# Node phase of a two-layer graph kernel: bias folded into centred weights, both powers in one call, finals split 2:2

### Which function is being tuned?

```python
def _layernorm(x, axis=-1, eps=1e-05):
    m = jnp.mean(x, axis=axis, keepdims=True)
    v = jnp.var(x, axis=axis, keepdims=True)
    return (x - m) / jnp.sqrt(v + eps)
...
    # layer 1, for all 100000 nodes of 256 features
    x_r = m @ Wskip.T + bskip                    # m = x @ W_n2m.T
    beta = jax.nn.sigmoid(jnp.concatenate([out, x_r, out - x_r], axis=-1) @ Wbeta.T)
    out = beta * x_r + (1.0 - beta) * out
    return out @ W_m2n.T
    edge_index = jnp.stack([src, dst])
    x = _layernorm(x + _L0_gnn_ref(x, edge_index, edge_attr_2, ...), axis=-1)
    x = _layernorm(x + _L1_gnn_ref(x, edge_attr_64, edge_index, ...), axis=-1)
```

### Which lines change?

The bias row goes into the weights: since the transposed rows, normalised, sum to zero over the features, a mean that is taken off each weight column and a share of the bias that is put on it, with 1.0 added to every transposed element by the copy out of PSUM, give the same sum as the bias product, which goes. Both powers of a step, that of the newest group's first variance and that of the second variance four groups back, are one GpSimd call over 8 columns a partition. The finals are two row blocks on GpSimd and two on ScalarE, and the square root of D goes into the second variance. The squares are written to a tile of their own, no longer to the output tile. The store's lag is 6, not 7. Stage lists that the diff doesn't show stay as they were, among them ScalarE's.

```diff
+                for k in range(KD):
+                    t.matmul(banks[:, 7, 0:D + 1], mean_m[:], w_node[:, k, :], start=k == 0, stop=False)
+                done(t.matmul(banks[:, 7, 0:D + 1], mean_1[:], brow[:, 1, :], start=False, stop=True))
...
+                for k in range(KD):
+                    link(v.tensor_tensor(w_node[:, k, :], w_node[:, k, :], banks[:, 7, 0:D + 1], ALU.add))
...
-            var1 = SS("node_var1", [P, 2, G])
-            rstd1 = SS("node_rstd1", [P, 2, G])
+            var = SS("node_var", [P, 2, 2, G])
+            rstd = SS("node_rstd", [P, 2, 2, G])
...
-            var2 = SS("node_var2", [P, 2, G])
-            rstd2 = SS("node_rstd2", [P, 2, G])
-            last_factor = SS("node_scale", [P, 2, 1])
-            power = SS("node_power", [P, G])
+            squared = SS("node_squared", [P, G, D])
+            power = SS("node_power", [P, 2, G])
...
+            LATE = 4
...
-                pipeline(sp, NGA, (load, 0), (store, 7), m=CH, slow=[(keep, 4)])
+                pipeline(sp, NGA, (load, 0), (store, 6), m=CH, slow=[(keep, 4)])
...
-                    sem_wait(dve, rstd1_ready, c)
+                    sem_wait(dve, rstd_ready, c)
...
-                    v.tensor_scalar(var1[:, slot % 2, :], mv[:, slot % 2, :, 1], EPS, None, ALU.add).then_inc(var1_ready, 1)
+                    sem_wait(dve, rstd_ready, c, back=2)
+                    v.tensor_scalar(var[:, slot % 2, 0, :], mv[:, slot % 2, :, 1], EPS, None, ALU.add).then_inc(var1_ready, 1)
...
-                    sem_wait(dve, rstd2_ready, c, back=2)
-                    v.tensor_scalar(var2[:, slot % 2, :], ssq[:, slot % 2, :], D * EPS, None, ALU.add).then_inc(var2_ready, 1)
-
-                def last_scale(c, slot, turn):
-
-                    sem_wait(dve, rstd2_ready, c)
-                    sem_wait(dve, last_ready, c, back=2)
-                    v.tensor_scalar(last_factor[:, slot % 2, :], rstd2[:, slot % 2, G - 1:G], float(D) ** 0.5, None, ALU.mult
-                                    ).then_inc(scale_ready, 1)
+                    sem_wait(dve, rstd_ready, c, back=2 - LATE)
+                    v.tensor_scalar(var[:, slot % 2, 1, :], ssq[:, slot % 2, :], 1.0 / D, EPS, ALU.mult, ALU.add).then_inc(var2_ready, 1)
...
-                pipeline(dve, NGA, (stats, 0), (residual_a, 3), (last_scale, 5), (aggregate, 0), (variance_2, 4),
+                dve.wait_ge(power_set, 2)
+                pipeline(dve, NGA, (stats, 0), (residual_a, 3), (aggregate, 0), (variance_2, LATE),
                          (normalise, 1), (variance_1, 0), (residual_b, 3), m=CH, slow=[(indices, 0), (places, 1), (combine, 5), (add_up, 6)])
...
                 g.memset(power[:], -0.5).then_inc(power_set, 1)
-                pool.wait_ge(power_set, 1)
-
-                def rstd_1(c, slot, turn):
-                    sem_wait(pool, var1_ready, c)
-                    g.tensor_tensor(rstd1[:, slot % 2, :], var1[:, slot % 2, :], power[:], ALU.pow).then_inc(rstd1_ready, 1)
-
-                def rstd_2(c, slot, turn):
-                    sem_wait(pool, var2_ready, c)
-                    g.tensor_tensor(rstd2[:, slot % 2, :], var2[:, slot % 2, :], power[:], ALU.pow).then_inc(rstd2_ready, 1)
+                g.memset(var[:], 1.0).then_inc(power_set, 1)
+                pool.wait_ge(power_set, 2)
...
+                def rstds(c, slot, turn):
+
+                    if not (isinstance(c, int) and c >= NGA):
+                        sem_wait(pool, var1_ready, c)
+                    sem_wait(pool, var2_ready, c, back=LATE)
+                    sem_wait(pool, last_ready, c, back=LATE + 2)
+                    h = slot % 2
+                    g.tensor_tensor(rstd[:, h], var[:, h], power[:], ALU.pow).then_inc(rstd_ready, 1)
 
                 def final(c, slot, turn):
 
-                    h = slot % 2
-                    sem_wait(pool, rstd2_ready, c)
+                    if isinstance(c, int) and c >= NGA:
+                        return
+                    sem_wait(pool, rstd_ready, c, back=-LATE)
+                    turned(c, turn, pool, out_stored, slot)
                     pool.sem_inc(begun, 1)
-                    for j in range(G - 1):
-                        last = g.tensor_scalar(xo[:, slot, j, :], x2[:, slot, j, :], rstd2[:, h, j:j + 1], float(D) ** 0.5,
-                                               ALU.mult, ALU.mult)
+                    for j in range(HALF):
+                        last = g.tensor_scalar(xo[:, slot, j, :], x2[:, slot, j, :], rstd[:, slot % 2, 1, j:j + 1], None, ALU.mult)
                     last.then_inc(out_ready, 1)
...
-                pipeline(pool, NGA, (rstd_2, 4), (rstd_1, 0), (final, 4), m=CH,
+                pipeline(pool, NGA + LATE, (rstds, 0), (final, LATE), m=CH,
                          slow=[(fetch_a, 0), (fetch_b, 1), (place_a, 2), (place_b, 3)])
...
                         y = banks[:, 4 + j, 0:D + 1]
                         t.matmul(y, xT[:, h, 0, j * P:(j + 1) * P], w_node[:, 0, :], start=True, stop=False)
-                        t.matmul(y, ones_bf[:], b_node[:], start=False, stop=False)
                         last = t.matmul(y, xT[:, h, 1, j * P:(j + 1) * P], w_node[:, 1, :], start=False, stop=True)
...
-                    a.activation(xT[:, h, :, :], banks[:, 0:2, :], ACT.Copy).then_inc(xT_ready, 1)
+                    a.activation(xT[:, h, :, :], banks[:, 0:2, :], ACT.Copy, bias=1.0).then_inc(xT_ready, 1)
...
-                    if not (isinstance(c, int) and c < U):
-                        act.wait_ge(out_stored[slot], 16 * turn)
+                    sem_wait(act, ssq_ready, c, k=G, back=1)
                     for j in range(j0, j0 + HALF):
-                        a.activation(xo[:, slot, j, :], x2[:, slot, j, :], ACT.Square, accum_out=ssq[:, h, j:j + 1]).then_inc(ssq_ready, 1)
+                        a.activation(squared[:, j, :], x2[:, slot, j, :], ACT.Square, accum_out=ssq[:, h, j:j + 1]).then_inc(ssq_ready, 1)
...
                 def final_last(c, slot, turn):
 
-                    sem_wait(act, scale_ready, c)
-                    a.activation(xo[:, slot, G - 1, :], x2[:, slot, G - 1, :], ACT.Copy, scale=last_factor[:, slot % 2, :]).then_inc(last_ready, 1)
+                    sem_wait(act, rstd_ready, c, back=-LATE)
+                    turned(c, turn, act, out_stored, slot)
+                    for j in range(HALF, G):
+                        last = a.activation(xo[:, slot, j, :], x2[:, slot, j, :], ACT.Copy, scale=rstd[:, slot % 2, 1, j:j + 1])
+                    last.then_inc(last_ready, 1)
```

More of the change, by code:

```diff
@@ L150, in gnn_kernel @@
         w_gate_x = S("w_gate_x", [M, P])
-        b_node = S("b_node", [3, D + 1], BF16)
+        mean_m = S("mean_minus", [P, P])
+        mean_1 = S("mean_plus", [1, P])
         b_qx = S("b_qx", [3, 2 * M + 1], BF16)
@@ L268, in _ @@
                 g.memset(pad_low[:], 0.0).then_inc(pool_step, 1)
+                g.memset(mean_m[:], -1.0 / D).then_inc(pool_step, 1)
+                g.memset(mean_1[:], 1.0 / D).then_inc(pool_step, 1)
                 g.iota(pos_i[:].rearrange("p (c j) -> p c j", j=G), [[C, CH], [1, G]], base=0,
                        channel_multiplier=G).then_inc(pool_step, 1)
-                pool.wait_ge(pool_step, 7)
+                pool.wait_ge(pool_step, 9)
                 g.affine_select(ident[:], ident[:], [[-1, P]], ALU.not_equal, 1.0, base=0,
@@ L283, in _ @@
                                 channel_multiplier=-1).then_inc(pool_step, 1)
-                pool.wait_ge(pool_step, 12)
+                pool.wait_ge(pool_step, 14)
                 g.affine_select(sel[:], sel[:], [[-1, P]], ALU.is_ge, 0.0, base=w - 1,
@@ L300, in _ @@
                 pe.wait_ge(ld, loads)
-                pe.wait_ge(pool_step, 14)
+                pe.wait_ge(pool_step, 16)
                 for k in range(4):
@@ L340, in _ @@
                     for b, (t0, rows) in enumerate(blocks):
-                        last = t.transpose(banks[:, 4, a * 256 + t0:a * 256 + t0 + rows],
-                                           f_dir[0:rows, b, a, :], ident[0:rows, 0:rows])
-                done(last)
+                        t.transpose(banks[:, 4, a * 256 + t0:a * 256 + t0 + rows],
+                                    f_dir[0:rows, b, a, :], ident[0:rows, 0:rows])
+                for k in range(KD):
+                    t.matmul(banks[:, 7, 0:D + 1], mean_m[:], w_node[:, k, :], start=k == 0, stop=False)
+                done(t.matmul(banks[:, 7, 0:D + 1], mean_1[:], brow[:, 1, :], start=False, stop=True))
                 pe.wait_ge(dve_step, 6)
@@ L369, in _ @@
                 dve.wait_ge(ld, loads)
-                dve.wait_ge(pool_step, 14)
+                dve.wait_ge(pool_step, 16)
                 done(v.tensor_copy(rhs_a[:, 0:F], ident[0:F, 0:F]))
@@ L397, in _ @@
                 link(v.tensor_copy(w_e[0:R, M:2 * M], banks[0:R, 5, 0:P]))
-                for i in range(2):
+                for i in range(1):
```

(12 more changed lines are left out.)

### What did one profiled run look like?

The page is one execution under the profiler, slowest core; times in us unless marked ns, Lnnn a source line. Parts: engine busy times, 40 slices in busy tenths (PEclk is TensorE's granted clock), DMA queues, the critical chain, the costliest instruction groups (busy, mean ns, idle before and its releaser), DMA issues. The chain is left out here.

```text
span 3082.6 us, 57151 instructions
## 1 busy us (share of the span) xinstructions
PE 2801.9 (91%) x14271; PEld 2042.5 (66%) x14271; DVE 2346.3 (76%) x7817; ACT 1499.6 (49%) x4464; POOL 2087.6 (68%) x2282
## 2 busy tenths in 40 slices
PE   3999999999999999985878469999999999999994
PEld 2666666666666666654556247777777777777774
DVE  4777787777778777767999567777777778777752
ACT  0555555555555555555555234444444445454442
POOL 1788888888888888875565464666666676666422
PEclk7999999999999999996575678999888999999986
DMA  2566666666666666644555432222222222222100
GB/s 75 161 199 198 195 201 195 195 195 199 197 196 201 191 202 198 195 162 131 164 171 163 148 92 62 75 75 74 75 75 74 74 80 75 77 74 75 43 23 26
DMA packets 179334, 406.84 MB, mean 132 GB/s; under 512 B 66497, under 2 KB 84000, under 8 KB 179236
## 3 DMA queue, kind: packets, MB, share of 16 engines
q1 hardware_dynamic: 128400, 328.93, 33.7%
q0 software_dynamic: 50176, 76.79, 8.8%
q10 hardware_dynamic: 660, 0.15, 0.0%
HBM read 251.87 MB, written 180.12 MB: 140 GB/s over the span
## 5 line engine op out<-in xcount | busy, mean ns | idle before, releaser
L756 PE MATMUL banks<-w_node,node_xT 128*128 128x257 f32 x1568 | 550.5, 433 | 0.0
L754 PE MATMUL banks<-w_node,node_xT 128*128 128x257 f32 x1568 | 469.5, 381 | 1.1 <-ACT node_xT L793 1.1
L618 DVE SCALAR_TENSOR_TENSOR node_x<-banks,node_beta,node_x 128x256 f32<-128x256 f32 x784 | 340.4, 475 | 51.9 <-ACT node_beta L799 51.8
L799 ACT ACTIVATE node_beta<-banks 128x2 f32<-128x2 f32 x392 | 67.5, 172 | 573.3 <-PE banks L756 569.2
L816 ACT ACTIVATE node_out<-node_x 128x256 f32<-128x256 f32 x784 | 317.1, 406 | 3.3
L699 POOL TENSOR_SCALAR node_out<-node_x,node_rstd 128x256 f32<-128x256 f32 x588 | 281.6, 479 | 48.6 <-POOL node_rstd L691 0.8
L480 POOL DMA_INDIRECT out<-a_out,a_out_index x196 | 223.0, 1138 | 130.5 <-ACT a_out L1386 73.1
L756 PEld LDWEIGHTS banks<-w_node,node_xT 128*128 128x128 f32 x1568 | 233.5, 188 | 94.9 <-issue 0.4
L754 PEld LDWEIGHTS banks<-w_node,node_xT 128*128 128x128 f32 x1568 | 275.7, 191 | 27.9 <-ACT node_xT L793 1.5
L476 POOL DMA_INDIRECT s_rows<-in_x,s_index x196 | 196.8, 1004 | 133.6 <-DVE s_index L902 84.9
L587 DVE BATCH_NORM_STATS2 node_stats<-node_x 128x6 f32<-128x256 f32 x784 | 273.3, 409 | 12.4 <-DMA node_x<-in_x 12.4
(11 more groups left out here) (255 smaller groups left out, 6794.9 us busy)
## 6 DMA issues: line engine op xcount, KB each, us to landing
node_x<-in_x SPq DMA_DIRECT2D x196, 512.0 KB, 5.8
out<-node_out SPq DMA_DIRECT2D x195, 512.0 KB
src_rows<-m_rows SPq DMA_DIRECT2D x49, 512.0 KB
touched<-s_total SPq DMA_DIRECT2D x49, 512.0 KB
a_rows<-src_rows SPq DMA_DIRECT2D x49, 512.0 KB, 3.7
a_rows<-touched SPq DMA_DIRECT2D x49, 512.0 KB, 4.6
s_mask<-mask_rows SPq DMA_DIRECT2D x49, 128.0 KB
a_mask<-mask_rows SPq DMA_DIRECT2D x49, 128.0 KB
```

The source lines that it names most:

```text
L618: last = v.scalar_tensor_tensor(x2[:, slot, j, :], banks[:, 4 + j, 0:D], beta[:, h, j:j + 1], x1[:, slot, j, :], ALU.mult, ALU.add)
L754: t.matmul(y, xT[:, h, 0, j * P:(j + 1) * P], w_node[:, 0, :], start=True, stop=False)
L756: last = t.matmul(y, xT[:, h, 1, j * P:(j + 1) * P], w_node[:, 1, :], start=False, stop=True)
```

### What were the times without the change?

| | |
|---|---|
| time, median of 3 runs | 3085.11 us (3081.23 to 3087.29) |
| span of the profiled execution | 3082.6 us |
| node phase, 400 to 1300 us | 135 groups in 900 us, 6.67 us each |
| busy there, 700 to 1000 us (of 300) | TensorE 300.00, VectorE 236.59, GpSimd 255.94, ScalarE 160.19 us |
| granted TensorE clock there, DMA share | 1.00, 0.63 |
| waits, 400 to 1300 us | SyncE for ScalarE's final 697.3 us in 135 (longest 6.5); VectorE's second variance for the squares 156.5 us in 135; statistics for a load 5.6 us in 8 |

### What was predicted before the run?

The prediction took the prefetch loop final, store, load, statistics, final as the bound: 1.2, 5.8, 4.2 and 3.8 us make 15.0 us over two groups, 7.5 against 6.67 us a group, adding 163 us: 3250 us, range 3130 to 3370.

### Did it help?

Change in run time: +5.5%.

The changed kernel took 3244.9 us (median of 4 runs, 3229.1 to 3276.1) against 3083.4 us (median of 4, one more than in the table above): ratio 1.055, 95% interval 1.048 to 1.061. It is 162 us slower; 3250 us was forecast. The profiled execution is one of 3229.1 us, with a span of 3227.4 us.

The account below looks back on a forecast made before the run.

Parts of the forecast that it names:

- The forecast of the loop: Node phase, SyncE's loads behind stores awaiting ScalarE's final: 15.0 us over two groups, 7.5 us a group, 163 us added.
- Final's end to the load's issue: Part of the node-phase loop from a final through the store to the load's issue, put at 1.2 us.
- Landing of a load: Part of the node-phase loop in which a load's rows arrive, put at 5.8 us.
- Statistics to the end of the final: Node-phase loop: statistics to normalised rows, 4.2 us, then transposes to final's end with the second final, 3.8 us.
- TensorE's clock: Node phase: TensorE, now with gaps, may be granted less clock, pushing the time further up; no size given.
- What the bias product is worth: TensorE, node phase: removal frees 0.20 us for each of four row blocks, 0.8 us a group, 160 us in all.
- GpSimd's final: GpSimd, node phase: it loses one final and one power call; no change in a final's cost was claimed.
- The strongest way to the other side: Loads land much earlier than 5.8 us (below 4.1) with thinner traffic, keeping most of 160 us: about 2960 us.

### Why was the prediction right, and where it was off?

**The main cause.** The changed kernel is 162 us slower because its stores go out one step earlier in SyncE's list (lag 6 for 7), and each load of rows stands in the same in-order queue behind a store that waits for ScalarE's final. So a load goes out later, and VectorE's statistics wait for it: 239 us in 900, where it was 5.6. With the lag put back to 7 and nothing else the changed kernel took 3043.9 us, not 3244.9. The kernel before with lag 6 and nothing else took 3250.3 us. And with stores at lag 6 but issued by ScalarE, out of the loads' way, it took 3046.2 us. The loop runs final, store, load, statistics, residual, products, transposes, final. It carries three groups a turn at lag 7, two at lag 6 and one at lag 5. Measured a turn: 15.0 us at lag 6 (7.50 us a group) and 15.8 us at lag 5 (kernel time 4805.8 us, one run). A third of 15 us is 5.0 us, and no run at lag 7 took less than 5.66 us a group, so there the loop isn't seen. It can't be seen by busy shares either: SyncE was waiting for the final before as well, 697 us in the 900 us looked at, and that cost nothing while the loads still came in time.

**The forecast of the loop: right.** The prediction named this queue and this wait, and gave 15.0 us for two groups, 7.5 us a group and 163 us more; it was 7.50 us a group and 162 us more. That the mechanism is right, the runs above show. That the number fits to 1 us is in part luck, as two of its terms were off and cancelled.

**Its terms, against the means over the 120 groups from 400 to 1300 us.** The measured terms add up to 15.0 us as well.
- Final's end to the load's issue, put at 1.2 us: 1.1 us.
- Landing of a load, put at the 5.8 us of the kernel before: 5.0 us from issue to statistics (4.8 us in the median to the landing). The loads are faster, but thinner traffic is not shown to be the reason: with the lag at 7 the changed kernel's loads landed in 4.2 us at 200 GB/s, and the kernel before took 5.8 us at 196 GB/s. What makes the difference stays open.
- Statistics to the end of the final, put at 4.2 + 3.8 = 8.0 us: 5.0 + 3.9 = 8.9 us. The first part is where the path was drawn wrong, straight from the normalised rows to the transposes. The rows are normalised after 4.4 us, near the 4.2 put down, but the transposes start later: in one turn at 707.14, 2.0 us after the rows were ready at 705.13. TensorE's list has two row blocks of products of the group before ahead of the transposes, and those wait for the residual, which stands behind the late statistics in VectorE's list. The prediction had no term for them. A late load delays everything behind it in two in-order lists.

**TensorE's clock: right in direction.** The prediction said that gaps might cost clock. The granted clock was 1.00 before, 0.91 in the changed kernel and 0.72 at lag 5. In one turn TensorE waited 4.99 us for the residual. After it, pairs of products started 0.86 us apart (704.57, 705.43), where they start 0.43 us apart at the full level of 2.4 GHz, so they ran at the level of 1.2 GHz; by 708.62 they were back at 0.43. The Trainium skill, "TensorE: Matmul & The Clock Gate", section "What's actually happening", has these same two levels and says that the gated one is the default, which activity releases; the trace agrees. As the slow products lie inside the loop (3.55 us for two row blocks in that turn, where 1.74 would do), the clock lengthens the loop that took it away. What this is worth in all was not isolated by a run. It is not the main cause: the kernel before, with lag 6 alone, was granted 0.95 to 0.97 and lost as much.

**What the bias product is worth: the size was off.** The prediction put its removal at 0.20 us a row block, 160 us in all, which would end near 2925 us if TensorE bound. It was 0.41 us a row block (1.28 before, 0.87 after): the two other products also start sooner behind one another. In the change as made this gain is wholly hidden under the loop. Four row blocks would make 1.64 us a group, so about 5.0 us in place of 6.67; the fastest run, at 5.66 us a group, shows only part of that as time.

**GpSimd's final: not foreseen.** The prediction counted one final less on GpSimd and had no term for a change in what one costs, 0.48 us before. Dropping its second operation, the multiplication by the square root of D, made it 0.92 us. At lag 7 that is the bound: 3043.9 us with one operation, 2870.7 with two (the second a multiplication by 1.0). At lag 6 it costs nothing: with the two-operation form and the lag of 6 the kernel took 3259.6 us. So the change without the lag, and with a final of two operations, is 6.8% faster (0.932, 0.930 to 0.934) than the kernel before. What one step of the lag costs depends on the rest: 169 us in the kernel before, 201 us in the changed one, and 389 us in the one with the cheap final, since a loop hides what an engine saves.

**The strongest way to the other side** was that loads land below 4.1 us with thinner traffic. They came down from 5.8 to 4.8 us in the median, rather more than half of the way, but the longer path behind the load took that back.

### What carries over to other kernels?

Where loads and stores share an in-order queue, count how many iterations lie between a load's issue and its use, with the waits of the stores ahead of it; then divide the length of that loop by this number and compare it with the pace of the busiest engine. While the quotient is under that pace, a step less in such a lag should cost nothing; no run here shows such a step. Once it is over the pace, the step costs the whole difference: here 7.50 against 6.50 us a group, times 196 groups, is 196 us, and 201 were measured. Gains on the engines then vanish. When a change brings several savings and one change of order, time the order alone: here two runs with one number changed, 3043.9 and 3250.3 us, found the cause, and a third with the stores in another queue, 3046.2 us, tied it to the shared queue. The Trainium skill, "Perfetto Trace Analysis", section "Optimization Strategy", says to look for the gaps of the contended engine and for what releases them; here that leads from TensorE's 4.99 us gap to the residual, and only the next wait back, at the statistics, names the load.

### What did the runs show of the hardware that was not expected?

- On GpSimd a product of 128x256 f32 with one scalar a partition took 912 ns at least with one operation and 927 in the median (392 of them), and 478 ns in the median with two operations (588 in the kernel before); with the second operation a multiplication by 1.0 it was 494. The Trainium skill, "GPSIMD Engine Reference", section "3.1 Elementwise — side-by-side cycle accounting", says that with up to two operations an element the ports bind, at about one cycle. By that rule both forms would cost the same. Here they differ by a factor of 1.9. Why the shorter form is slower wasn't looked into.
- GpSimd's power call: 1.01 and 1.11 us for 4 columns a partition in the kernel before (two calls a group), 1.68 us for 8 in one. Merging saved 0.44 us a group.
- A product of 3 rows in bf16 between products of 128 rows in f32 cost 0.41 us where its own share of the row was 0.20: each f32 product beside it took 0.54 us to the next start, and 0.43 to 0.44 without it. Whether that is the change of type or the small weight load in between stays open.
- A load of 512 KB landed in 5.8 us in the median in the kernel before (196 GB/s in all), in 4.8 us in the changed kernel (172 GB/s) and in 4.2 us in the changed kernel with the lag at 7 (200 GB/s). Traffic alone does not order these times; what does stays open.
